# Every third step's table rows evicted by VectorE, in the front of a graph network kernel

## The chip, the cores and the metric

The kernel runs on one core of a Trainium2 chip. TensorE (PE) multiplies matrices into PSUM, VectorE (DVE) and ScalarE (ACT) read PSUM and SBUF, GpSimd (POOL) works on SBUF, and SyncE (SP) here only issues DMAs. Each engine takes its own instructions in order and waits on semaphores. The metric is the device time of one execution in microseconds, the median of several runs.

## The reference, cut to what matters

12500 nodes of 128 values, 200000 edges. Each node row is normalized, cut at zero and multiplied by a linear map; the edges gather rows of that result, weigh them by functions of their length and add them up at their destination.

```python
h = jnp.maximum(_layernorm(x, axis=-1), 0.0)
# inside _L0_gnn_ref(h, node_vec1, ...):
l1_s, l1_v = fctp(x_s, x_v, lin1_ws, lin1_wv, MUL)   # s = xs @ ws * a * inv, v likewise
gs = l1_s[edge_src]
gv = l1_v[edge_src]
...
return concatenate([sc_s + alpha * l2_s, sc_v + alpha * l2_v])
x = x + that
```

The change lies in the computing of `l1_s` and `l1_v`, for all nodes, before the first edge is touched.

## The kernel before

The program has three parts with a barrier of all engines between them: the **front**, which computes the table of all 12500 rows in DRAM (`lin_table`) from which the edges gather; the **edge loop**, 65 rounds of four groups of 768 edges; and the output. Only the front is touched.

The front runs over 98 blocks of 128 nodes, four to a step (`NB`), so 24 whole steps (`STEPS`) and step 24 with the two blocks left. A step n passes through all engines:

- SyncE loads `xq` for step n (`load_x`, six buffers) and later stores the finished rows (`store`, L250), which come from `lin_out`, three buffers. Between them it issues small loads of the weights (`load_weights`).
- VectorE takes the statistics of the four blocks (`stats`, L434), and joins them to mean and variance (`means`, L440). In every second step it takes the reciprocal of the standard deviation of two steps (`factor`, L446) and multiplies it by the node's attribute (`scale`, L451), which makes `row_scale`.
- GpSimd subtracts the mean (`normalize`, L322), which makes `h`, and in steps 4 to 19 clears a piece of `agg` behind it.
- TensorE turns `h` (`turn`, L388) into `psT`; ScalarE copies that to `hT` with the cut at zero (`copy_hT`, L357); TensorE multiplies by the weights into `psN` (`product`, L395), which has two buffers.
- ScalarE evicts `psN` to `lin_out` (`evacuate`, L365): four activations of one block each, every block times its column of `row_scale`. It also takes the square roots for `std` (L349), for two steps at a time.

The orders are written out by hand, per engine. ScalarE's round n is: the root for the pair n/2 + 1 (n even), `copy_hT(n + 1)`, `evacuate(n)`. The root for steps n and n + 1 needs the means of both, so in round 6, for instance, it needs the means of step 9. TensorE's round n is `turn(n + 1)`, `product(n)`; the product waits until `psN`'s buffer, of step n - 2, has been evicted. VectorE's round n is `stats(n)`, `factor(n/2 - 1)` (n even), `means(n)`, `scale(n/2 - 1)` (n even). So VectorE may run about four steps ahead of ScalarE, and `factor` holds it there.

Beside the steps VectorE has other work in the same queue: in rounds 10, 12 and 14, behind the step's own, `windows(0)` to `windows(2)` (from L462), which look for the smallest and largest destination of each group of edges; and behind the last step `places` (from L491) and some closing work (to L562) for the edge loop.

The front ends when SyncE has seen all stores land (L312) and all engines have met at the barrier (L237).

Of the kernel before, what the change touches and what calls it, by code (L numbers as in the profile page):

```python
# [36 lines left out]
P = 128  # L37
# [44 lines left out]
def at_least(eng, sem, value):  # L82

    if not isinstance(value, int) or value > 0:
        eng.wait_ge(sem, value)


def gnn_kernel(nc, x, src, dst, sh, dist, node_vec, sc_ws, sc_wv, lin1_ws, lin1_wv,
# [41 lines left out]
    with ExitStack() as top:  # L130
# [33 lines left out]
        with ExitStack() as st:  # L164
# [3 lines left out]
            def sem(name):  # L168
                return st.enter_context(nc.semaphore(name))
# [45 lines left out]
            attr_zeroed, weights_zeroed, filled, shaped, iotas = (  # L215
                sem("attr_zeroed"), sem("weights_zeroed"), sem("filled"), sem("shaped"), sem("iotas"))
            mean_kept = sem("mean_kept")
            agg_zero, windows_set = sem("agg_zero"), sem("windows_set")
            bn_done, mean_ready, std_ready, rstd_ready, scale_set = (
                sem("bn_done"), sem("mean_ready"), sem("std_ready"), sem("rstd_ready"), sem("scale_set"))  # L220
# [8 lines left out]
            CLEAR_POOL = AGG * 3 // 4  # L229
            PIECES = 16  # L230
            PAIRS_1 = -(-(STEPS + 1) // 2)

            def pair_cols(m):

                return slice(2 * m * NB, min(2 * (m + 1) * NB, NBLK))

            with nc.Block() as block:  # L237
                @block.sync
                def _(sp):
# [5 lines left out]
                                sp.dma_start(xq[0:REST_ROWS[r], n % XB, r], rest_rows(x, r)).then_inc(x_in[n % XB], 16)  # L245

                    def store(n):
                        sp.wait_ge(evacuated, n + 1)
                        if n < STEPS:
                            sp.dma_start(node_rows(lin_table, n), lin_out[:, n % OB]).then_inc(lin_stored[n % OB], 16)  # L250
                        else:
                            for r in range(REST):
                                sp.dma_start(rest_rows(lin_table, r), lin_out[0:REST_ROWS[r], n % OB, r]).then_inc(lin_stored[n % OB], 16)
# [89 lines left out]
                @block.scalar  # L343
                def _(act):
                    def sqrt(m):

                        act.wait_ge(mean_ready, min(2 * m + 2, STEPS + 1))
                        cols = pair_cols(m)
                        act.activation(std[:, cols], mean_all[:, cols, 1], ACT.Sqrt, bias=eps[:, 0:1]).then_inc(std_ready, 1)  # L349

                    def copy_hT(n):

                        if n <= STEPS:
                            act.wait_ge(transposed, n + 1)
                            if n >= HB:
                                act.wait_ge(lin_done, n - HB + 1)
                            act.activation(hT[:, n % HB, 0:blocks(n) * P], psT[:, n % 2, 0:blocks(n) * P], ACT.Relu).then_inc(hT_ready, 1)  # L357

                    def evacuate(n):
                        act.wait_ge(lin_done, n + 1)  # L360
                        act.wait_ge(scale_set, n // 2 + 1)
                        at_least(act, lin_stored[n % OB], 16 * (n // OB))
                        for k in range(blocks(n)):
                            blk = n * NB + k
                            last = act.activation(lin_out[:, n % OB, k, :], psN[:, n % 2, k, :], ACT.Copy, scale=row_scale[:, blk:blk + 1])  # L365
                        last.then_inc(evacuated, 1)

                    act.wait_ge(filled, 1)
                    sqrt(0)
                    copy_hT(0)  # L370
                    for n in range(STEPS + 1):
                        if n % 2 == 0 and n // 2 + 1 < PAIRS_1:
                            sqrt(n // 2 + 1)
                        copy_hT(n + 1)
                        evacuate(n)
                        if n in (3, 5, 7):
                            b, rows = (n - 3) // 2, group_blocks()[(n - 3) // 2][1]
                            act.wait_ge(dst_in[b], 16)
                            act.activation(dst_f[0:rows, b, :], dst_i[0:rows, b, :], ACT.Copy).then_inc(dst_real, 1)

                @block.tensor
                def _(pe):
# [7 lines left out]

                    def product(n):
                        pe.wait_ge(hT_ready, n + 1)
                        at_least(pe, evacuated, n - 1)
                        for k in range(blocks(n)):
                            last = pe.matmul(psN[:, n % 2, k, :], hT[:, n % HB, k * P:(k + 1) * P], w_lin1[:], start=True, stop=True)  # L395
                        last.then_inc(lin_done, 1)
# [32 lines left out]
                def _(dve):  # L429
# [18 lines left out]
                    def scale(m):  # L448

                        dve.wait_ge(rstd_ready, m + 1)  # L450
                        dve.tensor_tensor(row_scale[:, pair_cols(m)], rstd[:, pair_cols(m)], attr_lin[:, pair_cols(m)], ALU.mult).then_inc(scale_set, 1)  # L451

                    def windows(b):

# [77 lines left out]
                    for n in range(2, STEPS + 1):  # L532
# [3 lines left out]
                        means(n)  # L536
                        if n % 2 == 0:
                            scale(n // 2 - 1)
                        if n == 8:
                            dve.tensor_copy(iota1[:], iota_i[:]).then_inc(const_step, 1)  # L540
                            dve.wait_ge(const_step, 2)
# [7 lines left out]
                            widest_span()  # L549
                    factor(PAIRS_1 - 1)  # L550
                    scale(PAIRS_1 - 1)
                    places()
                    near_turns()
                    dve.wait_ge(mean_ready, STEPS + 1)
# [804 lines left out]
```

## Time and profile before

| | us |
|---|---|
| median of 3 runs | 2078.52 (2077.29 to 2079.92) |
| the profiled execution | 2077.13 |
| its span in the trace | 2075.2 |
| of it the front, to the first instruction of ScalarE behind the barrier | 69.0 |
| ScalarE's evictions in the front, 98 activations | 28.4 busy |
| ScalarE's copies to `hT` in the front | 15.4 busy |
| VectorE's statistics and means in the front | 30.0 busy |

In the timelines each row has the start in us, the time in us from the first start to the last end of the merged instructions, the engine, the line, the operation, what is written and read, the count, and in square brackets the idle time of that engine just before and what ended it. A row with an engine that ends in q is of its queue, as SPq for the issuing of DMAs. A product of four blocks shows as eight matmuls. In the groups by line the columns after the count are busy us, mean ns of one, and idle us before them with what ended it.

### The profile page before, as it was taken

The numbers are of one execution on the slowest core, as the hardware profiler recorded it, in microseconds if no ns is written. First come the engines' busy times: TensorE is split into PE (matmuls) and PEld (weight loads), VectorE is DVE, ScalarE is ACT, GpSimd is POOL, SyncE is SP. The second block draws the span as 40 slices with busy tenths as digits, with TensorE's granted clock in tenths as the row PEclk, the third lists the DMA queues.
The fourth block names the chain that finished last, engine by engine and source line by source line (L and its number), as shares of the span: only waits on it lengthen the run. The fifth ranks groups of instructions, "written<-read, shape, count | busy, mean of one in ns | idle before, by whom it ended". The sixth has DMA issues, their size and how long they took to land. (4 is left out here: it accounts for less than half of the span.)

```text
span 2075.2 us, 42789 instructions
## 1 busy us (share of the span) xinstructions
PE 1791.7 (86%) x9991; PEld 1217.4 (59%) x9991; DVE 1660.9 (80%) x4500; ACT 1121.9 (54%) x3242; POOL 1517.7 (73%) x1619
## 2 busy tenths in 40 slices
PE   6599989988998898889888888898988898889883
PEld 6466666666665666556556555565655555556552
DVE  8688888878888888878777877877787878788877
ACT  6565655555555656544444555454545544555545
POOL 5577777777777777777777777777777777777770
PEclk9799999999999989999899989989998999998996
DMA  7433232323223232222222222222222222222224
GB/s 220 110 70 66 64 69 66 69 64 68 66 63 68 66 70 63 60 56 60 58 59 56 59 59 57 58 59 58 57 59 59 58 58 59 59 58 58 59 59 131
DMA packets 334451, 142.05 MB, mean 68 GB/s; under 512 B 249827, under 2 KB 308892, under 8 KB 334428
## 3 DMA queue, kind: packets, MB, share of 16 engines
q0 software_dynamic: 50016, 102.51, 18.9%
q1 hardware_dynamic: 284412, 39.28, 11.6%
q8 instruction: 8, 0.13, 0.0%
q14 instruction: 15, 0.12, 0.0%
HBM read 127.87 MB, written 13.75 MB: 68 GB/s over the span
## 5 line engine op out<-in xcount | busy, mean ns | idle before, releaser
L795 POOL DMA_INDIRECT lin_g<-lin_table,src_ix x1563 | 1482.3, 948 | 486.7 <-issue 476.0
L965 ACT ACTIVATE lin_sh<-lin_g,meta 128x128 f32<-128x128 f32 x1563 | 484.4, 389 | 197.6 <-DMA lin_g<-lin_table,src_ix 196.9
L840 PE MATMUL ps_w<-w,h 128*128 128x256 f32 x1566 | 488.9, 457 | 5.9 <-DVE msg L1169 3.3
L852 PE MATMUL ps_near<-msg,onehot 128*64 128x257 f32 x3126 | 423.3, 407 | 0.0
L1138 DVE TENSOR_TENSOR lin_sh<-lin_g,ps_meta 128x576 f32<-128x576 f32 (+1 forms) x261 | 196.4, 753 | 278.1 <-DMA lin_g<-lin_table,src_ix 277.4
L840 PEld LDWEIGHTS ps_w<-w,h 128*128 128x128 f32 x1566 | 374.1, 272 | 51.0 <-ACT h L954 11.4
L864 PE MATMUL ps_sums<-far_hot,near_sums 128*128 128x128 f32 x1044 | 203.8, 323 | 204.8 <-DVE agg L1196 204.1
L864 PEld LDWEIGHTS ps_sums<-far_hot,near_sums 128*128 128x128 f32 x1044 | 153.2, 211 | 366.0 <-issue 365.1
L852 PEld LDWEIGHTS ps_near<-msg,onehot 128*64 128x64 f32 x3126 | 213.2, 145 | 180.8 <-issue 110.2
L820 PE MATMUL ps_h<-rbf,w 32*128 32x192 f32 x1044 | 240.0, 349 | 18.6 <-DVE rbf L1125 18.0
L947 ACT ACTIVATE h<-ps_h 128x384 f32<-128x384 f32 x261 | 127.8, 490 | 214.4 <-PE ps_h L820 214.1
L830 PE MATMUL ps_h<-h,w 64*64 64x384 f32 x1044 | 226.4, 510 | 0.0
L976 ACT ACTIVATE sumT<-ps_sums 128x256 f32<-128x256 f32 x261 | 100.3, 384 | 232.3 <-PE ps_sums L864 212.9
L1164 DVE TENSOR_TENSOR msg<-lin_sh,ps_w 128x576 f32<-128x576 f32 (+1 forms) x261 | 195.3, 748 | 33.9 <-PE ps_w L840 15.3
L1155 DVE TENSOR_REDUCE dot<-lin_sh 128x192 f32<-128x576 f32 (+1 forms) x261 | 210.1, 805 | 0.0
L972 ACT ACTIVATE near_sums<-ps_near 128x257 f32<-128x257 f32 x261 | 98.7, 378 | 190.5 <-PE ps_near L852 189.6
L1174 DVE TENSOR_TENSOR msg<-w_s,ps_meta 128x576 f32<-128x576 f32 (+1 forms) x261 | 193.7, 742 | 0.0
L820 PEld LDWEIGHTS ps_h<-rbf,w 32*128 32x128 f32 x1044 | 162.7, 185 | 38.5 <-issue 22.0
L954 ACT ACTIVATE h<-ps_h 128x384 f32<-128x384 f32 x261 | 128.3, 491 | 75.1 <-PE ps_h L830 73.4
L1196 DVE SCALAR_TENSOR_TENSOR agg<-ps_sums,at_lo,agg 128x130 f32 x261 | 90.7, 348 | 66.6 <-PE ps_sums L874 66.2
L1152 DVE TENSOR_TENSOR onehot<-iota,ps_meta 128x384 f32<-128x384 f32 (+1 forms) x261 | 142.2, 545 | 0.0
L872 PEld LDWEIGHTS ps_sums<-near_sums,far_hot 128*128 128x128 f32 x522 | 77.6, 188 | 103.3 <-issue 102.0
(150 smaller groups left out, 1905.4 us busy)
## 6 DMA issues: line engine op xcount, KB each, us to landing
lin_g<-lin_table,src_ix POOLq DMA_INDIRECT x1563
dist_in<-in_edge_weight SPq DMA_DIRECT2D x67, 96.0 KB
xq<-in_x SPq DMA_DIRECT2D x24, 256.0 KB, 3.6
lin_table<-lin_out SPq DMA_DIRECT2D x24, 256.0 KB, 3.0
x_in<-in_x SPq DMA_DIRECT2D x24, 256.0 KB
out_dram<-skip SPq DMA_DIRECT2D x24, 256.0 KB
src_ix<-in_src SPq DMA_DIRECT2D x268, 3.0 KB, 4.4
meta<-in_edge_attr SPq DMA_DIRECT2D x264, 12.0 KB
```

The source lines that it names most:

```text
L795: pool.indirect_dma_start(lin_g[rows, u, t, :], None, lin_table, bass.IndirectOffsetOnAxis(ap=src_ix[rows, u, col:col + 1], axis=0)).then_ ...
L820: mm = pe.matmul(ps_h1[:, part * SEG:(part + 1) * SEG], w1[rows, 2 * k + part, :], rbf[rows, :], start=True, stop=True)
L830: mm = pe.matmul(ps_h2[lo:lo + HID, 0:UNIT], w2[lo:lo + HID, lo:lo + HID], h1[lo:lo + HID, k % 2, :], start=True, stop=True)
L840: mm = pe.matmul(ps_w[:, 2 * j * P:(2 * j + 2) * P], cols[:, j, :], w3[:], start=True, stop=True)
L852: mm = pe.matmul(ps_near[half * NEAR:(half + 1) * NEAR, 0:MSG + 1], onehot[:, u % 2, t, :], msg[:, u % 2, t, :], start=(j == 0), stop=(j = ...
L864: mm = pe.matmul(ps_sumT[:, c * P:(c + 1) * P], near_sums[:, u % 2, c * P:(c + 1) * P], far_hot[:, u, :], start=True, stop=True)
L965: last = act.activation(lin_sh0[:, u % 2, j, :], lin_g[:, u, j, :], ACT.Copy, scale=meta[:, u, harm_col(j):harm_col(j) + 1])
L1138: dve.tensor_tensor(lin_sh[:, h], lin_v(u)[:, h], sh_vec(u)[:, h], ALU.mult).then_inc(lin_sh_ready, 1)
L1152: dve.tensor_tensor(onehot[:, u % 2, h], iota1[:, 0:NEAR].unsqueeze(1).to_broadcast([P, TILES, NEAR])[:, h], ps_key(u).unsqueeze(2).to_bro ...
L1155: dve.tensor_reduce(dot[:, h], lin_sh[:, h].rearrange("p t m c -> p t c m"), AX_X, ALU.add).then_inc(dot_ready, 1)
L1164: dve.tensor_tensor(o10[:, h], scaled[:, h, MUL:].rearrange("p t (m c) -> p t m c", m=3), spread_m(w_part(2))[:, h], ALU.mult).then_inc(o1 ...
L1174: dve.tensor_tensor(o01[:, h], spread_m(w_s[:])[:, h], sh_vec(u)[:, h], ALU.mult).then_inc(msg_ready, 1)
```

## The change

`by_dve(n)` chooses the steps 2, 5, 8, 11, 14, 17, 20 and 23. For these ScalarE leaves the eviction out of its round. VectorE does it in its round n + 3, behind that round's means and `scale`: one product of `psN`'s four blocks with `row_scale`'s four columns spread over 128 elements each. It waits for the product, the scale and the store that last used the buffer of `lin_out`. Step 23 has no round n + 3; its eviction stands behind the last `scale` and ahead of `places`. TensorE and SyncE wait, by `wait_evicted`, on a semaphore of the engine that evicts the step.

```diff
+            def by_dve(n):
+                return n % 3 == 2 and 0 <= n < STEPS
+            def wait_evicted(eng, n):
+                if n >= 0:
+                    mine = sum(by_dve(k) for k in range(n + 1))
+                    eng.wait_ge(evicted_dve if by_dve(n) else evacuated, mine if by_dve(n) else n + 1 - mine)
...
                     def store(n):
-                        sp.wait_ge(evacuated, n + 1)
+                        wait_evicted(sp, n)
...
                         copy_hT(n + 1)
-                        evacuate(n)
+                        if not by_dve(n):
+                            evacuate(n)
...
                     def product(n):
                         pe.wait_ge(hT_ready, n + 1)
-                        at_least(pe, evacuated, n - 1)
+                        wait_evicted(pe, n - 2)
...
+                    def evict(n):
+                        dve.wait_ge(lin_done, n + 1)
+                        dve.wait_ge(scale_set, n // 2 + 1)
+                        at_least(dve, lin_stored[n % OB], 16 * (n // OB))
+                        scaling = row_scale[:, n * NB:(n + 1) * NB].unsqueeze(2).to_broadcast([P, NB, DIM])
+                        dve.tensor_tensor(lin_out[:, n % OB], psN[:, n % 2], scaling, ALU.mult).then_inc(evicted_dve, 1)
...
                         if n % 2 == 0:
                             scale(n // 2 - 1)
+                        if by_dve(n - 3):
+                            evict(n - 3)
...
                     factor(PAIRS_1 - 1)
                     scale(PAIRS_1 - 1)
+                    for n in range(STEPS - 2, STEPS):
+                        if by_dve(n):
+                            evict(n)
                     places()
```

Where it moves instructions, in the order of the program. First VectorE in its rounds 8 and 9, before:

```order
L434 BN_STATS bn<-xq 128x6 x4
L446 RECIPROCAL rstd<-std 128x8
L440 BN_AGGR mean_all<-bn 128x2 x4
L451 TENSOR_TENSOR row_scale<-rstd,attr_lin 128x8
L540 CAST iota<-iota_i 128x128
L542 TENSOR_SCALAR harmonic<-harmonic_i 128x1
L544 TENSOR_SCALAR per_turn<-harmonic 128x1
L545 RECIPROCAL per_harmonic<-harmonic 128x1
L434 BN_STATS bn<-xq 128x6 x4
```

and after:

```order
L446 BN_STATS bn<-xq 128x6 x4
L458 RECIPROCAL rstd<-std 128x8
L452 BN_AGGR mean_all<-bn 128x2 x4
L463 TENSOR_TENSOR row_scale<-rstd,attr_lin 128x8
L471 TENSOR_TENSOR lin_out<-psN,row_scale 128x512
L562 CAST iota<-iota_i 128x128
L564 TENSOR_SCALAR harmonic<-harmonic_i 128x1
L566 TENSOR_SCALAR per_turn<-harmonic 128x1
L567 RECIPROCAL per_harmonic<-harmonic 128x1
L446 BN_STATS bn<-xq 128x6 x4
```

The eviction of step 5 has come in ahead of a few small constants and the statistics of step 9. Next VectorE in round 14, where `windows(2)` begins behind the scale, before:

```order
L434 BN_STATS bn<-xq 128x6 x4
L446 RECIPROCAL rstd<-std 128x8
L440 BN_AGGR mean_all<-bn 128x2 x4
L451 TENSOR_TENSOR row_scale<-rstd,attr_lin 128x8
L462 TENSOR_REDUCE near<-dst_f 8x2
L466 SCALAR_TENSOR_TENSOR inside<-dst_f 8x768
```

and after:

```order
L446 BN_STATS bn<-xq 128x6 x4
L458 RECIPROCAL rstd<-std 128x8
L452 BN_AGGR mean_all<-bn 128x2 x4
L463 TENSOR_TENSOR row_scale<-rstd,attr_lin 128x8
L471 TENSOR_TENSOR lin_out<-psN,row_scale 128x512
L482 TENSOR_REDUCE near<-dst_f 8x2
L486 SCALAR_TENSOR_TENSOR inside<-dst_f 8x768
```

The eviction of step 11 now stands between the scale and the whole of `windows(2)`. Last VectorE behind its last step, where `places` begins, before:

```order
L440 BN_AGGR mean_all<-bn 128x2 x2
L451 TENSOR_TENSOR row_scale<-rstd,attr_lin 128x8
L446 RECIPROCAL rstd<-std 128x2
L451 TENSOR_TENSOR row_scale<-rstd,attr_lin 128x2
L491 CAST base_i<-psW 128x264
L493 TENSOR_SCALAR off_i<-base_i 128x264
```

and after:

```order
L452 BN_AGGR mean_all<-bn 128x2 x2
L463 TENSOR_TENSOR row_scale<-rstd,attr_lin 128x8
L458 RECIPROCAL rstd<-std 128x2
L463 TENSOR_TENSOR row_scale<-rstd,attr_lin 128x2
L471 TENSOR_TENSOR lin_out<-psN,row_scale 128x512
L511 CAST base_i<-psW 128x264
L513 TENSOR_SCALAR off_i<-base_i 128x264
```

The eviction of step 23 stands ahead of all the closing work.

## Rows read from the trace of the kernel before

**Rows 1.** Stretches: us, busy PE, PEld, DVE, ACT, POOL, clock, DMA share, GB/s.

```profile
25.70:42.00 16.30, 10.98 (x77) 9.91 (x75) 15.82 (x77) 10.53 (x35) 8.22 (x12) 0.90 0.82 225
42.00:58.00 16.00, 14.66 (x106) 13.41 (x106) 10.44 (x74) 13.46 (x45) 11.67 (x14) 0.89 0.64 180
```

**Rows 2.** Groups by line, ScalarE, 0 to 140 us: the eviction of before.

```profile
L365 ACT ACTIVATE lin_out<-psN,row_scale 128x128 f32<-128x128 f32 x98 | 28.4, 396 | 4.5 <-DMA lin_table<-lin_out 2.5 <-PE psN L395 2.0
```

**Rows 3.** Groups by line, VectorE, the whole span, shapes kept apart.

```profile
L1164 DVE TENSOR_TENSOR msg<-lin_sh,ps_w 128x576 f32<-128x576 f32 x260 | 194.8, 749 | 33.9 <-PE ps_w L840 15.3 <-issue 11.5 <-ACT lin_sh L965 6.9
L1166 DVE TENSOR_TENSOR msg<-lin_sh,ps_w 128x192 f32<-128x192 f32 x260 | 90.3, 347 | 0.0
L1184 DVE TENSOR_TENSOR skip<-rows_in,x_in 128x512 f32 x24 | 16.4, 684 | 0.0
```

**Rows 4.** Timeline from 18.9 to 25.9 us, steps 3 to 10.

```profile
19.00 1.14 ACT L365 ACTIVATE lin_out<-psN,row_scale 128x128 f32<-128x128 f32 x4 [1.50 <-DMA lin_table<-lin_out]
...
21.46 0.14 DVE L451 TENSOR_TENSOR row_scale<-rstd,attr_lin 128x8 f32<-128x8 f32 x1
...
21.60 1.59 PE L395 MATMUL psN<-w_lin,hT 128*128 128x128 f32 x8 [1.88 <-ACT hT L357]
...
22.85 0.38 DVE L440 BATCH_NORM_AGGREGATE mean_all<-bn 128x2 f32<-128x6 f32 x4
...
24.99 0.31 ACT L349 ACTIVATE std<-mean_all,eps 128x8 f32<-128x8 f32 x1
...
25.75 0.95 DVE L462 TENSOR_REDUCE near<-dst_f 128x2 f32<-128x768 f32 x1
```

**Rows 5.** Timeline from 26 to 42 us, steps 8 to 14.

```profile
27.45 1.16 PE L395 MATMUL psN<-w_lin,hT 128*128 128x128 f32 x8
...
28.57 0.87 DVE L434 BATCH_NORM_STATS2 bn<-xq 128x6 f32<-128x128 f32 x4
...
29.47 0.38 DVE L440 BATCH_NORM_AGGREGATE mean_all<-bn 128x2 f32<-128x6 f32 x4
...
30.98 0.94 DVE L462 TENSOR_REDUCE near<-dst_f 128x2 f32<-128x768 f32 x1
...
35.03 0.30 ACT L349 ACTIVATE std<-mean_all,eps 128x8 f32<-128x8 f32 x1 [1.81 <-DVE mean_all L440]
...
35.87 2.08 PE L395 MATMUL psN<-w_lin,hT 128*128 128x128 f32 x8 [2.04 <-ACT hT L357]
...
36.14 0.93 DVE L462 TENSOR_REDUCE near<-dst_f 8x2 f32<-8x768 f32 x1
```

**Rows 6.** Timeline from 42 to 58 us, steps 12 to 20.

```profile
45.11 1.51 PE L395 MATMUL psN<-w_lin,hT 128*128 128x128 f32 x8
...
51.21 1.06 PE L395 MATMUL psN<-w_lin,hT 128*128 128x128 f32 x8
...
53.32 0.32 ACT L349 ACTIVATE std<-mean_all,eps 128x8 f32<-128x8 f32 x1
...
56.63 1.15 ACT L365 ACTIVATE lin_out<-psN,row_scale 128x128 f32<-128x128 f32 x4 [0.99 <-DMA lin_table<-lin_out]
```

**Rows 7.** Timeline from 56 to 69 us, the end of the front.

```profile
61.50 0.42 DVE L491 CAST base_i<-psW 128x264 int32<-128x264 f32 x1
...
61.74 2.02 PE L395 MATMUL psN<-w_lin,hT 128*128 128x128 f32 x12 [0.33 <-ACT hT L357]
...
64.99 1.54 SPq L253 DMA_DIRECT2D lin_table<-lin_out  x2
...
65.66 0.18 DVE L557 COPY w_sc<-w_sc_m 128x32 f32<-128x32 f32 x1 [0.38 <-DMA w_lin<-in_lin_wv]
...
66.57 0.28 DVE L562 TENSOR_SCALAR w<-w 128x256 f32<-128x256 f32 x1
...
68.99 1.28 ACT L934 ACT_TABLE_LOAD   x1 [4.40 <-PEq L237]
```

**Rows 8.** Waits of SyncE's DMA queue, 0 to 69 us: us, times, longest.

```profile
SPq L312 <- DMA lin_table<-lin_out: 1.3, 1, 1.3
```

More of the change, by code:

```diff
@@ L217, in gnn_kernel @@
             mean_kept = sem("mean_kept")
+            evicted_dve = sem("evicted_dve")
             agg_zero, windows_set = sem("agg_zero"), sem("windows_set")
```

## The prediction

> **What bounds the kernel now.** I read the page first, to see how much of the span the front can be. It is the part up to the barrier behind which ScalarE's first instruction of the edge loop starts, at 69 us of 2075.2. Everything that the change touches lies ahead of that barrier, so the question is by how much the barrier moves; the edge loop and the output behind it keep their time. Then I read the timeline of the front engine by engine, and the busy times of its stretches.
>
> Two regimes follow each other. From 25.7 to 42 us VectorE is busy 15.82 of 16.30 us and ScalarE 10.53 [rows 1]: here the three `windows` blocks lie between the statistics, and ScalarE sits idle until VectorE's means are there, 1.81 us before 35.03 for instance [rows 5]. From 42 to 58 us ScalarE is the fullest of the two, 13.46 of 16.00 against VectorE's 10.44 [rows 1], and VectorE is ahead. Before 25.7 ScalarE also leads, but it has been held by a store: the eviction of step 3 waited 1.50 us for a DMA until 19.00 [rows 4]. The front ends with SyncE, which waits 1.3 us for the last store after issuing it [rows 7, 8].
>
> So ScalarE's relief is worth something only outside the middle stretch, and whatever VectorE gets inside it moves the end at full price.
>
> **The change part by part.** It does what it says: the order of the instructions has eight products of 128x512 on VectorE (steps 2, 5, 8, 11, 14, 17, 20, 23) and 32 activations fewer on ScalarE. The 98 activations were busy 28.4 us [rows 2], 0.29 us each, so ScalarE is freed of 8 x 4 x 0.29 = 9.3 us, 1.16 us a step.
>
> *The price of one eviction on VectorE.* No row shows this product before. The same operation reading PSUM takes 0.347 us at 192 elements and 0.749 us at 576; one of 512 elements from SBUF takes 0.684 us [rows 3]. Between the PSUM ends a straight line gives 0.347 + 0.402 x 320/384 = 0.68 us at 512. I take 0.70 with the hand-over by semaphore; the ends for the range are 0.35 and 0.75.
>
> *What it queues behind.* VectorE takes its instructions in order, and the eviction of step n stands behind the means of step n + 3. It waits for the product of step n on TensorE. While it waits, everything behind it on VectorE stands still: the statistics and means of step n + 4, on which GpSimd's subtraction and ScalarE's square roots wait, and at steps 8 to 14 the `windows` blocks.
>
> *Term A, step 5, up to the first windows block.* VectorE is through with `row_scale` at 21.46 + 0.14 = 21.60, but the product of step 5 runs from 21.60 to 23.19 [rows 4]. That product does not come sooner by the change: the eviction of step 3 is still ScalarE's and still held by the store until 19.00, and what step 2 saved is lost in that wait. So VectorE stands until 23.2 and evicts until 23.9. From the end of `row_scale` to the end of the means of step 9 it took 23.23 - 21.60 = 1.63 us; now they end at 25.55, 2.3 us later. Most of this is slack, since VectorE then waited for the square root at 24.99 [rows 4]. Now that root waits for the means, and VectorE has the statistics and means of step 10 still to do, 0.87 us and 0.38 us, 1.28 us from the start of the one to the end of the other by the pair at 28.57 and 29.47 [rows 5]: 25.55 + 1.28 = 26.8 against 25.75 for the first reduction of the block [rows 4]. **+1.0 us.**
>
> *Term B, step 8.* It stands behind the means of step 11, which started at 29.47. The product of step 8 was done by 27.45 + 1.16 = 28.6 [rows 5], so there is no wait even with both shifted, but VectorE is the full engine: **+0.7 us**, and the second block starts at 30.98 + 1.7.
>
> *Term C, step 11.* It stands behind the means and `row_scale` of step 14, directly ahead of the third block, which started at 36.14 [rows 5]. The product of step 11 hangs on the means of step 13 over the root (35.03) and `hT`, and ran 35.87 to 37.95 [rows 5]: VectorE arrives 1.8 us before its end, stands, and then evicts. 1.8 + 0.7 = **+2.5 us**. The eight matmuls took 2.08 us here, after 2.04 us of idle time, and 1.16 us at step 8 [rows 5]; if they take 1.16 us the term is 1.6. The third block and all that follows is then late by 1.0 + 0.7 + 2.5 = 4.2 us.
>
> *Term D, 42 to 60 us.* Here ScalarE is relieved of steps 14, 17, 20 and 23, 4.6 us in all. I expect little of it back, because VectorE loses its lead in the same places. The product of step 14 ends at 45.11 + 1.51 + 4.2 = 50.8, that of step 17 at 51.21 + 1.06 + 4.2 = 56.5 [rows 6]. Behind the second, VectorE evicts until 57.2 and has the means of step 21 at 57.2 + 1.28 = 58.5; the root that needs them was at 53.32 [rows 6], so it is 5.1 us late, more than 4.2. After it ScalarE has the room to win: its wait of 0.99 us for a store at 56.63 [rows 6] goes, and step 20 is no longer its own. I take back that wait and a third of step 20's 1.16 us, 1.4 us: the lateness is 3.7 us at the last steps, **-0.5 us** against 4.2. The ends: +0.9 with nothing back, -4.6 if VectorE never holds anyone.
>
> *Term E, the tail.* The eviction of step 23 stands ahead of VectorE's closing work, which before ran beside the last products, from 61.50 to 66.57 + 0.28 = 66.85, with 0.38 us of waiting in it [rows 7], so 4.97 us. The two last products ran from 61.74 and took 2.02 us; that of step 23 is the first eight of the twelve matmuls and ends near 62.9. With 3.7 us on it VectorE evicts from 66.6 to 67.3 and closes at 67.3 + 4.97 = 72.3. SyncE's end was 64.99 + 1.54 + 1.3 = 67.8 [rows 7, 8], now 71.5 with the same 3.7. VectorE is last by 0.8 us, where it had 1.0 us to spare: **+0.8 us**.
>
> The edits at nothing: the second semaphore for SyncE's stores and TensorE's products costs no time of its own, since each still waits for one count; that cover is the in-order queue of stores, and where VectorE's eviction is late (steps 5, 11) the loads behind the store on SyncE are late too, but they are six steps ahead. GpSimd's queue has nothing moved.
>
> Sum: 4.2 - 0.5 + 0.8 = **+4.5 us**. The profiled execution took 2077.13 us (its span 2075.2 and 1.9 around it), which gives 2081.6. The median of the runs is 1.4 us above that execution; with it I forecast **2083.0 us**.
>
> **The rivals.**
> *The relief comes through (faster).* If VectorE finds each product done, the freed 9.3 us count, less the two evictions in VectorE's own stretch, 1.4 us: 7.9 us gained, 2078.5 - 7.9 = 2070.6. For it: ScalarE is full in the last stretch. Against it: the rows of terms A and C show VectorE arriving 1.6 and 1.8 us before the product. It decides from the point where VectorE reaches the eviction later than the product's end. The Trainium skill, TensorEngine Tiling (Array Packing), section PSUM Bottleneck, advises to use both ScalarE and VectorE to evacuate PSUM; by that rule this rival would be the forecast, while the trace here shows VectorE full where a part of the evictions goes.
> *The last stretch pays the stall back (no change).* Terms A to C hold, but after 42 us ScalarE's 4.6 us come back in full and the tail stays hidden: 4.2 - 4.6 = -0.4, 2078.1. A milder form, half of it back and step 11's product at 1.16 us, gives 4.2 - 0.9 - 2.3 + 0.8 = +1.8, 2080.3. For it: ScalarE's share there [rows 1]. Against it: the root of term D.
> *Each stand feeds the next (slower still).* TensorE, idle while VectorE stands, takes 2.08 instead of 1.16 us also for steps 8, 14 and 17, and VectorE waits for each: 4.5 + 2 x 0.9 = +6.3, 2084.8.
>
> **How the numbers follow.** Forecast, +3 to +6: 0.60. Payback, -1 to +3: 0.27. Stand feeds stand, over +6: 0.07. Relief comes through: 0.06. A measurement of this kernel can tell about 0.2%, 4.2 us, from no change, and the forecast sits just above that bound: of its 0.60 I count 0.45 as slower by over 0.2% and 0.15 within it. So slower 0.45 + 0.07 = 0.52; same 0.15 + 0.27 + 0.01 = 0.43; faster 0.05. The range runs from the payback's milder form less the scatter of the runs (2079.6) to the third rival and as much above it (2086.2); below it lie some 0.15, above it 0.05.
>
> **What would show it.** In the profile after, VectorE's product into `lin_out` should show idle time ended by TensorE's `psN`, some 10 us over the eight, the largest ahead of the third `windows` block, which starts near 40.4; the edge loop's first instruction on ScalarE should start near 73.5 instead of 68.99 [rows 7]; VectorE's last instruction of the front should end after SyncE's last store has landed. The edge loop should take the same time. I am wrong if the eviction waits for nothing (relief), if it takes over 1 us itself (a price none of the rows shows), or if the front is shorter than 68 us.

## The result and the profile after

The changed kernel took 2083.53 us, the median of 9 runs (2081.72 to 2085.05), the kernel before 2077.53 us in 9 runs beside it (2075.11 to 2080.9). The ratio is 1.0027, with a 95% interval of 1.0019 to 1.0035. That is slower by 6.0 us by the medians and by 5.6 by the ratio, and the forecast was 2083.0. The profiled execution took 2081.72 us, its span is 2079.9. The total came as forecast; a part of it came from a place that the prediction had excluded, and most of what follows is about that place.

The first view answers to [rows 1 and 2]: the two stretches, and the groups that write `lin_out` from 0 to 140 us. Columns are those of [rows 1]; in a group they are busy time, mean ns and idle time before it.

```profile
25.70:42.00 16.30, 10.38 (x72) 9.34 (x71) 15.15 (x69) 7.65 (x23) 8.41 (x12) 0.90 0.78 214
42.00:58.00 16.00, 13.38 (x98) 12.56 (x99) 12.07 (x83) 10.92 (x34) 11.23 (x14) 0.89 0.59 165
...
L376 ACT ACTIVATE lin_out<-psN,row_scale 128x128 f32<-128x128 f32 x66 | 18.9, 375 | 4.8 <-PE psN L407 2.9 <-DMA lin_table<-lin_out 1.6
L471 DVE TENSOR_TENSOR lin_out<-psN,row_scale 128x512 f32<-128x512 f32 x8 | 5.5, 688 | 9.3 <-PE psN L407 9.3
```

ScalarE is relieved as the change says (98 activations became 66, 28.4 us became 18.9), but TensorE did no more for it in either stretch (busy 10.38 us for 10.98, and 13.38 for 14.66). VectorE's eviction takes 0.69 us, and 9.3 us of idle time stand before the eight of them, ended by TensorE. The timeline of the front, which answers to [rows 4 to 7]:

```profile
22.28 0.69 DVE L471 TENSOR_TENSOR lin_out<-psN,row_scale 128x512 f32<-128x512 f32 x1 [1.21 <-PE psN L407]
25.75 0.94 DVE L482 TENSOR_REDUCE near<-dst_f 128x2 f32<-128x768 f32 x1
29.68 0.66 DVE L471 TENSOR_TENSOR lin_out<-psN,row_scale 128x512 f32<-128x512 f32 x1
31.50 0.94 DVE L482 TENSOR_REDUCE near<-dst_f 128x2 f32<-128x768 f32 x1
36.17 1.16 PE L407 MATMUL psN<-w_lin,hT 128*128 128x128 f32 x8 [2.61 <-ACT hT L368]
37.37 0.69 DVE L471 TENSOR_TENSOR lin_out<-psN,row_scale 128x512 f32<-128x512 f32 x1 [0.84 <-PE psN L407]
37.98 0.93 DVE L482 TENSOR_REDUCE near<-dst_f 8x2 f32<-8x768 f32 x1
47.76 0.69 DVE L471 TENSOR_TENSOR lin_out<-psN,row_scale 128x512 f32<-128x512 f32 x1 [2.35 <-PE psN L407]
55.10 0.30 ACT L360 ACTIVATE std<-mean_all,eps 128x8 f32<-128x8 f32 x1 [1.88 <-DVE mean_all L452]
62.46 2.02 PE L407 MATMUL psN<-w_lin,hT 128*128 128x128 f32 x12 [0.35 <-ACT hT L368]
63.66 0.69 DVE L471 TENSOR_TENSOR lin_out<-psN,row_scale 128x512 f32<-128x512 f32 x1 [1.34 <-PE psN L407]
65.72 0.99 SPq L264 DMA_DIRECT2D lin_table<-lin_out  x2
68.87 0.29 DVE L587 TENSOR_SCALAR w<-w 128x256 f32<-128x256 f32 x1
70.02 1.28 ACT L959 ACT_TABLE_LOAD   x1 [4.88 <-PEq L248]
```

The stands of VectorE before the evictions, the late third block (37.98 against 36.14), ScalarE's root that waits for VectorE's means (55.10), and the closing work behind the last eviction are all there. But the front is only 1.0 us longer in this execution (70.02 against 68.99). The rest of the 4.7 us between the two spans lies behind the barrier. The gathers show most of it: one row each from the line view of the kernel before and after, with count, least, median and largest duration in ns, and the start of the first and the last.

```profile
L795 POOL DMA_INDIRECT lin_g<-lin_table,src_ix x1563: 925/945/1274, 69.8 to 2027.0; - x196
```

```profile
L820 POOL DMA_INDIRECT lin_g<-lin_table,src_ix x1563: 922/944/1359, 70.8 to 2030.6; - x196
```

From the first gather's start to the last one's it is 1957.26 us before and 1959.85 after. The 1563 gathers follow each other at 1.25 us, in both kernels, and set the pace of the edge loop. A round is 24 gathers. Of those that came late, by over 0.05 us (39 before, 45 after), six lie in round 0 and nearly all others in rounds 3 to 25, where VectorE also sums the skip rows. One such round, of before:

```profile
256.62 0.39 PE L874 MATMUL ps_sums<-w_lin,sumT 128*128 128x64 f32 x2
257.16 0.35 DVE L1196 SCALAR_TENSOR_TENSOR agg<-ps_sums,at_lo,agg 128x130 f32 x1 [0.84 <-PE ps_sums L874]
257.56 0.94 POOL L795 DMA_INDIRECT lin_g<-lin_table,src_ix  x1 [0.30 <-issue]
258.35 0.68 DVE L1184 TENSOR_TENSOR skip<-rows_in,x_in 128x512 f32 x1
258.81 1.05 POOL L795 DMA_INDIRECT lin_g<-lin_table,src_ix  x1 [0.30 <-issue]
```

and the same round of after:

```profile
258.16 0.39 PE L899 MATMUL ps_sums<-w_lin,sumT 128*128 128x64 f32 x2
258.83 0.35 DVE L1221 SCALAR_TENSOR_TENSOR agg<-ps_sums,at_lo,agg 128x130 f32 x1 [0.96 <-PE ps_sums L899]
259.05 0.95 POOL L820 DMA_INDIRECT lin_g<-lin_table,src_ix  x1 [0.30 <-issue]
260.02 0.69 DVE L1209 TENSOR_TENSOR skip<-rows_in,x_in 128x512 f32 x1
260.30 1.22 POOL L820 DMA_INDIRECT lin_g<-lin_table,src_ix  x1 [0.30 <-issue]
```

The sum (both operands in SBUF) still runs when the next gather begins, and that gather takes 1.05 or 1.22 us instead of 0.945. It is as if the gather stood still from 0.126 us after its start until the sum ends: 258.35 + 0.68 - 258.81 - 0.126 = 0.10 us, and 260.02 + 0.69 - 260.30 - 0.126 = 0.28 us, which is what the two took too long. Over all 45 sums in three traces (before, after, and the longer program below) whose next gather took over 1.02 us, the point worked out in this way lies 0.123 to 0.131 us into it, with two exceptions, both of before, where another instruction of VectorE held the gather longer. The Trainium skill, SBUF — State Buffer, section "SBUF: two separate sides", says that a VectorE operation with two SBUF inputs and a GpSimd operation that reads SBUF exclude each other, and that whichever starts first has the ports for its whole instruction. The trace agrees for the gather that waits for the sum, with these numbers. It does not show the other side: the 24 sums of before took 0.679 to 0.714 us, though most of them began while a gather was running.

The sum is not the only one that holds gathers. The same reckoning fits, to some 0.01 us, gathers behind VectorE's `frac<-far,turn_half` (two operands in SBUF) and behind `far<-far` (one operand and the result in SBUF). The sum accounts for 1.9 and 2.5 us of lengthened gathers in the two traces of before and for 4.8 in each of the two of after; all other holds in rounds 0 to 25 together are 4.0 to 4.9 us in either kernel.

In the changed kernel the sum starts later in the gather's period (0.97 us behind the gather's start here, 0.79 before), so it holds the next one longer. The row ahead shows where that begins: the accumulation started 0.15 us after TensorE's last product ended before (256.62 + 0.39 to 257.16), and 0.28 us after (258.16 + 0.39 to 258.83). Between the two lies only VectorE's register instruction (0.069 us), and the pause behind its end is 0.049 us in the median of before and 0.173 in the median of after. No line of the edge loop was changed. What differs for VectorE is that its program ahead of the loop is longer: 8 products and 8 separate waits, 16 instructions.

So two theories stood for the added 6.0 us. **Front and hold:** the front costs 2 to 3 us by the predicted stands, and the gathers, held longer because VectorE's loop lies 16 instructions later, cost the rest. **Front alone:** all comes from the front, and the edge loop differs only by chance or by what the front leaves behind.

### The profile page after: what moved, and what is told of

Its sections match the earlier page's. It is cut to its first block and busy times, and to the rows that moved or that the text cites. A ratio compares the mean times of both kernels' runs of the same rounds, so it can differ in the third digit from the quotient of the medians.

```text
span 2079.9 us, 42765 instructions
## 1 busy us (share of the span) xinstructions
PE 1775.3 (85%) x9991; PEld 1207.5 (58%) x9991; DVE 1663.8 (80%) x4508; ACT 1111.7 (53%) x3210; POOL 1520.1 (73%) x1619
## 5 line engine op out<-in xcount | busy, mean ns | idle before, releaser
L889 PE MATMUL ps_sums<-far_hot,near_sums 128*128 128x128 f32 x1044 | 198.4, 317 | 222.2 <-DVE agg L1221 221.4
L889 PEld LDWEIGHTS ps_sums<-far_hot,near_sums 128*128 128x128 f32 x1044 | 148.9, 206 | 384.5 <-issue 383.6
```

Source lines behind the costliest of these rows:

```text
L889: mm = pe.matmul(ps_sumT[:, c * P:(c + 1) * P], near_sums[:, u % 2, c * P:(c + 1) * P], far_hot[:, u, :], start=True, stop=True)
```

## The experiments

Each ratio is to the kernel before as it ran beside that kernel. Each trace is of one execution, and the edge start alone scatters by 1.5 us with the front of before and by 2.2 with the changed one, so a table with all of them stands first. "Third block" and "edge start" are the starts of the third `windows` block and of ScalarE's first instruction of the edge loop; "gathers" is from the first one's start to the last one's, "pause" the median pause between the register instruction and the accumulation ahead of the sum. In the expectations the share rounds are rounds 0 to 25, `skip_sum` is the sum of the skip rows, and the gap is the pause (at 0.12 and 0.24 us with the register instruction counted in).

| kernel | median us | ratio (95%) | third block | edge start | gathers | pause ns |
|---|---|---|---|---|---|---|
| before | 2077.53 | | 36.14 | 68.99 | 1957.3 | 49 |
| same_before | 2077.29 | 0.9996 (0.9987 to 1.0005) | 35.69 | 68.57 | 1958.0 | 49 |
| after | 2083.53 | 1.0027 (1.0019 to 1.0035) | 37.98 | 70.02 | 1959.9 | 173 |
| same_after | 2083.52 | 1.0027 (1.0018 to 1.0036) | 39.29 | 72.15 | 1961.0 | 173 |
| sum_from_psum_before | 2072.7 | 0.9972 (0.9962 to 0.9983) | 35.20 | 68.51 | 1953.5 | 49 |
| sum_from_psum_after | 2075.6 | 0.9991 (0.9982 to 1.0) | 38.59 | 70.40 | 1952.2 | 172 |
| longer_program_before | 2080.31 | 1.0016 (1.0006 to 1.0025) | 35.32 | 67.50 | 1959.1 | 173 |
| longer_program_after | 2084.61 | 1.0036 (1.0024 to 1.0048) | 39.46 | 72.19 | 1961.2 | 49 |
| evictions_one_step_later | 2080.2 | 1.0015 (1.0006 to 1.0024) | 35.72 | 69.38 | 1961.5 | 173 |
| late_evictions_alone | 2077.45 | 1.0002 (0.9993 to 1.0011) | 35.92 | 67.60 | 1956.9 | 49 |
| early_evictions_alone | 2078.49 | 1.0004 (0.9995 to 1.0013) | 37.64 | 68.66 | 1957.4 | 49 |
| sum_in_place_before | 2072.96 | 0.9979 (0.9970 to 0.9988) | 35.39 | 67.80 | 1952.7 | 49 |
| longer_program_sum_in_place | 2073.81 | 0.9981 (0.9972 to 0.9990) | 35.35 | 69.04 | 1953.3 | 172 |
| late_evictions_sum_in_place | 2073.88 | 0.9983 (0.9974 to 0.9992) | 35.38 | 69.14 | 1953.9 | 49 |

**same_before and same_after.** Both kernels again, for a second trace of each.

> The kernel before, unchanged, as a second look. The first pair of profiles put only 1.0 us of the 4.7 us between them into the front (first instruction of the edge loop on ScalarE at 68.99 and 70.02); 2.6 us lie between the first and the last gather and 1.1 us behind it. Theory 1, the sum of two SBUF operands of the share rounds (skip_sum) delays the next gather, by how much hangs on when in the gather's 1.25 us it starts: this run shows again some 6 to 8 us of gathers over 1.25 us, all in rounds 3 to 25. Theory 2, chance of the one execution: the surplus of the gathers differs from the first look by 3 us or more. Time as before, within 1 us.

> The changed kernel, unchanged, as a second look. Theory 1: front at 70.0 +- 0.5 again, surplus of the gathers again near 10 us against 7, time +4 to +6 us against before. Theory 2 (chance): surplus anywhere from 5 to 11 us, and time against before nearer to +1 us.

The times repeated. The front of same_after did not stay at 70.0 +- 0.5: its edge start is 72.15. Over the two traces of each kernel the change adds 2.3 us up to the edge start, 2.8 us from the first gather to the last and 0.45 us behind it, 5.5 in all, which is the difference of the mean spans. The part in the gathers is not chance of one execution: rounds 0 to 25 took 785.3 and 786.5 us before, 788.2 and 788.6 after.

**sum_from_psum_before and sum_from_psum_after.** In both kernels the sum takes its first operand from PSUM, which leaves the scaling of the skip rows by `row_scale` out of the result.

```diff
-last = dve.tensor_tensor(skip[...], rows_in[:].rearrange("p b d -> p (b d)"),
+last = dve.tensor_tensor(skip[...], ps_skip[:, 0:NB * P],
                          x_in[:].rearrange("p b d -> p (b d)"), ALU.add)
```

> The kernel before with one edit in the edge loop: skip_sum takes its first operand from PSUM (ps_skip) and not from SBUF (rows_in); the scaling by row_scale is thereby left out of the result. The instruction is as long as before, some 0.7 us. Theory 1 (two SBUF operands hold up the gather): the long gathers of rounds 3 to 25 go, 4 to 6 us faster than before. Theory 2 (the long gathers have another cause): no change within 1 us.

> The changed kernel with the same edit of skip_sum. Theory 1: its long gathers go too, and what is left between the two kernels with this edit is the front alone, +1 to +2 us. Theory 2: the changed kernel stays 4 to 6 us behind the kernel before with the same edit.

Both got faster, by 4.9 and 7.9 us, and the difference between them fell from 6.0 to 2.9 us. The gather behind the sum took 0.944 us in the median in either, though the pause is 0.172 us in the changed one. So some 3 us of the 6.0 hang on the sum's hold of the gathers, and 2.9 do not; for these, the front, 1 to 2 had been expected.

**longer_program_before and longer_program_after.** Sixteen stores of one column to a spare tile behind VectorE's last instruction of the front.

```diff
 dve.tensor_scalar(w3[:], w3[:], float(HID ** -0.5), None, ALU.mult).then_inc(const_step, 1)
+for k in range(16):
+    dve.memset(spare[:, k:k + 1], 0.0)
```

> The kernel before, with 16 tiny stores to a spare tile behind VectorE's last instruction of the front: VectorE's program gets 16 instructions longer, as the change makes it, and no work of the front or of the edge loop moves (VectorE ends the front 2.1 us before ScalarE's first instruction of the edge loop, which is the room for them). Theory 1 (the sum of the skip rows runs some 0.12 us later in the gathers' period because the loop's code lies elsewhere): the first accumulation then stands 0.24 us behind its register instructions instead of 0.12, the sum starts some 7.12 to 7.13 us or more behind the round's first gather by the same step as in the changed kernel, the share rounds take some 788 us instead of 785 to 786.5, and the time is 2.5 us over that of before, ratio 1.0012. Theory 2 (the sum is late because of what the front leaves behind, not of the program's length): the gap stays 0.12 us, the share rounds take 785 to 786.5 us, ratio 1.0000 within 0.0008.

> The changed kernel with the same 16 tiny stores at the same place: its edge loop's code lies 32 instructions behind that of the kernel before. Theory 1 (place of the code): the gap ahead of the first accumulation is another than 0.24 us if the effect goes by the place within some block of code, and the share rounds then move from 788.4 toward 785.9 us, the time by up to 2.5 us below the changed kernel's (ratio to before 1.0015); if the code's place does not come back to a good one, it stays at 1.0028. Theory 2 (what the front leaves behind): share rounds 788 to 789 us, ratio 1.0027 to 1.0032, the front up to 0.5 us longer if the stores are not covered.

The kernel before, with nothing moved but the length of VectorE's program, is 3.0 us slower, ratio 1.0016, and its front is not longer (67.50). A round of it reads like one of after; the accumulation starts 0.28 us behind the product's end:

```profile
254.83 0.39 PE L877 MATMUL ps_sums<-w_lin,sumT 128*128 128x64 f32 x2
255.50 0.35 DVE L1199 SCALAR_TENSOR_TENSOR agg<-ps_sums,at_lo,agg 128x130 f32 x1 [0.93 <-PE ps_sums L877]
255.76 0.94 POOL L798 DMA_INDIRECT lin_g<-lin_table,src_ix  x1 [0.31 <-issue]
256.69 0.69 DVE L1187 TENSOR_TENSOR skip<-rows_in,x_in 128x512 f32 x1
257.01 1.19 POOL L798 DMA_INDIRECT lin_g<-lin_table,src_ix  x1 [0.30 <-issue]
```

That shows the cause of the pause: it was made by the program's length alone. The size is less certain: the trace has 1.3 us more in rounds 0 to 25 than the two of before, the timings 3.0 with an interval of 1.2 to 5.2. The changed kernel with 16 more came back to a pause of 49 ns, and rounds 0 to 25 to 786.3 us, as one reading of theory 1 allowed; but the total did not fall. The rounds behind took 1174.8 us, where all the other traces have 1171.0 to 1172.4, with 29 late gathers there instead of 1 to 10. What holds these is the same kind of collision with other instructions: behind round 25, `frac<-far,turn_half` lengthened 10 gathers by 1.8 us in all and `far<-far` 22 by 1.6, where before has 0.2 and 0.1 us. Here is one of each. By the reckoning above they are held for 1527.84 + 0.34 - 1527.88 - 0.126 = 0.17 and 1887.50 + 0.25 - 1887.51 - 0.126 = 0.11 us, and their 1.12 and 1.06 us are longer than the usual 0.945 by as much:

```profile
1527.84 0.34 DVE L1140 TENSOR_TENSOR frac<-far,turn_half 128x192 f32<-128x192 f32 x1
1527.88 1.12 POOL L823 DMA_INDIRECT lin_g<-lin_table,src_ix  x1 [0.30 <-issue]
...
1887.50 0.25 DVE L1132 TENSOR_SCALAR far<-far 128x192 f32<-128x192 f32 x1
1887.51 1.06 POOL L823 DMA_INDIRECT lin_g<-lin_table,src_ix  x1 [0.30 <-issue]
```

Why VectorE and the gathers meet there in this kernel alone is not shown.

**evictions_one_step_later.**

```diff
-if by_dve(n - 3):
-    evict(n - 3)
+if by_dve(n - 4):
+    evict(n - 4)
 ...
-for n in range(STEPS - 2, STEPS):
+for n in range(STEPS - 3, STEPS):
```

> The changed kernel, with each eviction on VectorE one step later in its order (behind the means of step n+4 instead of n+3, step 20's behind step 23's loads at the end). Theory 1 (the front lost its 2.2 us because VectorE stands before the evictions until TensorE's product is there, and statistics, square roots and window blocks wait behind it): the stands of VectorE on TensorE (9.3 us in all in the changed kernel) shrink below 4 us, the third window block starts nearer to 36.1 than to 38.0 us, ScalarE begins the edge loop at 68.7 to 69.5 us instead of 70.0 to 72.2, and the time falls by 1.5 to 2.5 us, ratio 1.0015 to 1.0020. Rival (TensorE, which needs the buffer of step n for step n+2, and SyncE's stores wait longer instead): the stands go from VectorE to TensorE, ScalarE begins the edge loop at 70 us or later, ratio 1.0025 or more.

The waits of VectorE on TensorE's `psN` (engine, line, who ended it, us in total, times, longest), of the changed kernel and of this one:

```profile
DVE lin_out L471 <- PE psN L407: 9.3, 7, 2.3
```

```profile
DVE lin_out L471 <- PE psN L407: 2.6, 2, 2.1
```

The stands fall from 9.3 to 2.6 us, the third block is back at 35.72, the edge start at 69.38, and the time falls by 3.3 us (1.5 to 2.5 expected, by the ratio 2.5), as the theory of the stands had it. What is left, 2.9 us over before, is what the longer program alone cost (3.0); the pause is 173 ns here too, and rounds 0 to 25 take 789.6 us. The last eviction still stands 2.08 us in the tail.

**late_evictions_alone and early_evictions_alone.** Only steps 14 to 23, or only steps 5 to 11, go to VectorE. Step 2 is in neither.

```diff
-return n % 3 == 2 and 0 <= n < STEPS
+return n % 3 == 2 and 12 <= n < STEPS     (late)
+return n % 3 == 2 and 4 <= n < 12         (early)
```

> The changed kernel with VectorE evicting steps 14, 17, 20 and 23 alone; steps 2, 5, 8 and 11 go back to ScalarE. My prediction put 4.2 us of the loss ahead of the third window block (steps 5, 8, 11), took 0.5 us back behind it and 0.8 us in the closing work (step 23). By it the window blocks come as in the kernel before (25.6, 30.7, 35.9 us), the root that ended the shortage of rows comes near 53.3 us, ScalarE begins the edge loop at 69.5 to 69.8 us, and the ratio is 1.0003 to 1.0006 without the edge loop's share, and 1.0012 to 1.0015 with it, if the program's length makes it. Rival (the late evictions carry the loss, by the square roots that wait for VectorE at 55 us): the edge loop begins at 70.5 us or later, ratio 1.0020 or more.

> The changed kernel with VectorE evicting steps 5, 8 and 11 alone; the other steps go to ScalarE. VectorE's program is about 6 instructions longer than before, of the kind that left the gap ahead of the accumulation at 49 ns when it was 8, so the edge loop should take what it takes before. Theory (the front's loss comes ahead of the third window block, from the statistics that wait behind these three evictions): third window block at 37.5 to 39.5 us, ScalarE's first instruction of the edge loop 2 to 3 us behind that of the kernel before (68.5 in the mean), gap 49 ns, share rounds 785 to 786.5 us, ratio 1.0010 to 1.0016. Rival (the freed ScalarE makes good the stall when it keeps the later evictions itself, or the two halves only lose together): ratio within 0.0005 of 1.

The late ones alone cost nothing (ratio 1.0002); their edge start, 67.60, came earlier than the 69.5 to 69.8 that were expected. The early ones alone delay the third block as predicted, to 37.64, but the expected 2 to 3 us at the edge start did not come: 68.66 us, ratio 1.0004, which is the rival's case. (In this trace the steps ran some 0.7 us ahead already at 20 us, so its edge start alone would flatter it.) These rows of early_evictions_alone show the delay and its end, the third block, a root and the edge start; in the changed kernel the same root started at 55.10, after 1.88 us of waiting for VectorE's means.

```profile
37.64 0.93 DVE L482 TENSOR_REDUCE near<-dst_f 8x2 f32<-8x768 f32 x1
...
54.59 0.32 ACT L360 ACTIVATE std<-mean_all,eps 128x8 f32<-128x8 f32 x1
...
68.66 1.28 ACT L959 ACT_TABLE_LOAD   x1 [3.78 <-PEq L248]
```

Without evictions of its own behind 42 us VectorE is ahead again and the root waits for nobody. In late_evictions_alone the same root waited 2.21 us for VectorE's means, but there was no delay ahead of it, and it started at 52.71. So it looks as if the front's loss were no sum over steps: the early evictions make a delay, and the late ones take away the slack that would have paid most of it back. Two things limit this: the medians put the early ones 0.9 us over before, inside the interval of the ratio, and no run has both halves without step 2.

**The sum in place.** ScalarE scales the skip rows in PSUM, the sum reads them there, and TensorE's next transposes wait for the sum.

```diff
-at_least(pe, sc_scaled, i)
+at_least(pe, skip_ready, i)
 ...
-last = act.activation(rows_in[0:rows, b, :], ps_skip[0:rows, b * P:(b + 1) * P], ACT.Copy,
+last = act.activation(ps_skip[0:rows, b * P:(b + 1) * P], ps_skip[0:rows, b * P:(b + 1) * P], ACT.Copy,
 ...
-last = dve.tensor_tensor(skip[...], rows_in[:].rearrange("p b d -> p (b d)"),
+last = dve.tensor_tensor(skip[...], ps_skip[:, 0:NB * DIM],
```

> The kernel before, in which ScalarE scales the skip rows in place in PSUM and VectorE's sum reads them from there, so that the sum has one operand in SBUF; TensorE's next transposes into that PSUM tile wait for the sum. Theory (the sum with two SBUF operands holds up the gather behind it): the gather behind the sum takes 0.94 to 0.95 us, the gathers longer than 1.3 us from start to start fall to some 20, the time falls by 4 to 5 us as with the sum that read unscaled rows, ratio 0.9975 to 0.9980. Rival (ScalarE's write into PSUM or TensorE's longer wait costs the gain): ratio 0.999 or more.

> The kernel before with the 16 tiny stores behind the front's last VectorE instruction, and the sum in place. The stores alone made 1.0016, with the gap ahead of the accumulation at 173 ns. Theory (the longer gap costs time because the sum then holds up the gather longer): the gap is 173 ns again, the gather behind the sum takes 0.94 to 0.95 us, and the time is within 1.5 us of the kernel with the sum in place alone. Rival (the gap costs time by itself, or something else in the loop is moved): 2.5 us or more above that kernel.

> Steps 14, 17, 20 and 23 evicted by VectorE, all others by ScalarE, and the sum in place. Theory (late evictions cost nothing in the front, and the sum's hold on the gathers is gone): the time of the kernel with the sum in place alone, less up to 1 us, 2071.5 to 2073.5 us, ratio 0.9972 to 0.9982: the fastest of all if the late evictions give the front anything. Rival (the two don't add): above 2075 us.

sum_in_place_before is faster than the kernel before by 4.6 us and than the changed one by 10.6. Late gathers fell to 21. With the 16 stores added the pause is 172 ns again, but the time rises by 0.85 us only, where it had been 3.0, and the intervals of the two ratios overlap: the pause costs, for the most part, through the sum's hold. The late gathers that are left stand behind other instructions, `frac<-far,turn_half` above all. A round of longer_program_sum_in_place, with the sum as late as in after (0.94 us behind the gather's start) and the next gather at its usual length:

```profile
258.13 0.94 POOL L798 DMA_INDIRECT lin_g<-lin_table,src_ix  x1 [0.30 <-issue]
258.15 0.34 DVE L1199 SCALAR_TENSOR_TENSOR agg<-ps_sums,at_hi,agg 128x130 f32 x1
259.07 0.69 DVE L1187 TENSOR_TENSOR skip<-ps_skip,x_in 128x512 f32 x1
259.38 0.94 POOL L798 DMA_INDIRECT lin_g<-lin_table,src_ix  x1 [0.30 <-issue]
```

The late evictions add nothing to it: 2073.88 us, 0.4 above the upper end of what was expected; it shows no gain over 2072.96, and the intervals of the two ratios overlap.

## Why the prediction was right, and where it was not

The forecast was +4.5 us, all of it in the front. Measured were +6.0: about 3 in the front and about 3 in the edge loop. The first by the edge starts (four traces with the whole change: 70.02, 72.15, 70.40, 72.19, mean 71.2; six with the front of before: 68.99, 68.57, 68.51, 67.50, 67.80, 69.04, mean 68.4; difference 2.8), by the pair with the sum from PSUM (2.9) and by evictions_one_step_later, which has little more than the longer program's cost left (2.9 against 3.0); the second by the same pair and by the longer program.

- **The price of an eviction** was 0.70, and 0.69 us is what it took. That the evictions queue behind the means of step n + 3 and VectorE stands there was right: 9.3 us in the first trace, 11.0 in same_after, where some 10 were forecast. It was shown by evictions_one_step_later.
- **Terms A to C.** By the same four and six traces the first block is late by 0.8 (forecast 1.0), the second by 0.7 more (0.7), the third by 1.8 more (2.5): 3.3 for 4.2. Term C was mis-sized by the product of step 11, which took 1.16, 1.93, 1.26 and 2.08 us in the four traces; the term was 1.3, 2.1, 1.4 and 2.2. The forecast took the 2.08 of [rows 5] and named 1.6 for a product of 1.16. Both lengths occur in either kernel, and they go by TensorE's granted clock during the product, the last figure but two in these rows of before and same_before (0.50 is 1.2 GHz, 1.00 is 2.4):

```profile
35.87:37.95 2.08, 2.08 (x9) 2.08 (x10) 2.08 (x7) 1.47 (x5) 2.08 (x4) 0.50 0.52 148
```

```profile
35.42:36.58 1.16, 1.16 (x10) 1.16 (x11) 1.16 (x7) 1.16 (x5) 1.16 (x3) 1.00 0.76 220
```

TensorE had been idle for 2.04 us just before in both, so the idle time that the prediction named beside the 2.08 does not tell which of the two it will be. Four of the six traces with the front of before have 1.16, so the row that the forecast read was not the usual one. In the changed kernel VectorE waits for this product. The granted clock was 0.95 and 0.87 in the two traces with the early edge starts (70.02, 70.40) and 0.55 and 0.50 in the two with the late ones (72.15, 72.19). The largest stand was not ahead of the third block (0.8 to 1.8 us) but before the eviction of step 14 (2.3 to 2.9).
- **Term D**, -0.5, was -0.9 (the last product of the front is late by 2.4). The root that was to be 5.1 late, 0.9 more than the block, is 3.3 late in the mean, no more than the block. The reason given, that the late evictions take VectorE's lead, fits the two halves alone; that the early ones would cost so little without them was not seen.
- **Term E**: VectorE is last, as said. SyncE's last store lands at 65.72 + 0.99 + 1.3 = 68.0, VectorE ends at 69.16, 1.1 us later (forecast 0.8). From the last product to the edge start the front lost 0.4 more.
- **"The edge loop and the output behind it keep their time"** is the step that failed. It was written because no line of the loop changes and the barrier parts it from the front. It left out that the loop has a collision whose price depends on 0.12 us of phase, and that the length of the program ahead of a loop can move that phase. Nothing in the diff tells it, but the line of the gathers of before, with a largest of 1274 ns against a median of 945, would have shown that the loop isn't steady. The runs put this at some 3 us: 2.8 from the first gather to the last, 2.6 of it held by the sum.

That the total came within 0.5 us is therefore partly luck: the front was put 1.7 us too high, the loop and what follows 3.2 too low, and the base 1.0 too high (the forecast stood on a median of 2078.52, before measured 2077.53). Of the rivals, the relief did not come, and each stand did not feed the next: the products of steps 8 and 17 took 1.16 and 1.06 us in all four traces, and that of step 14 1.59 to 1.92, as in the kernel before (1.13 to 1.92). The sum of that last rival names three steps and adds two, and the low end of the range lies 0.7 us below its rival while the high end lies 1.4 above; the forecast hangs on neither. The last stretch pays most of the stall back where ScalarE keeps its late evictions, as in early_evictions_alone.

What stays open: why 16 more instructions make a pause of 173 ns and 32 more do not, why the gathers of the later rounds in longer_program_after meet `frac` and `far`, and what the eviction of step 2 costs.

## What to carry to other kernels

Giving evictions to a second engine moves work into that engine's queue, where it waits for the producer with everything behind it; look for the point in the queue by which the product is surely done, and for who waits behind, before counting the relief. Read a duration that a forecast rests on in more than one trace, with the granted clock beside it. Slack spent in one stretch is gone in the next: the late evictions alone cost nothing three early ones some 1 us, and all eight together some 3 us in the front. And a loop that is not touched can still change: read the longest of its pacing instructions against the median, find who holds them up, and take that away first, since it is worth more (4.6 us here) than the change and leaves the loop nearly indifferent to what stands ahead of it (0.85 us for the 16 stores instead of 3.0).

## What the runs showed that was not expected

A sum on VectorE with both operands in SBUF stops a gather on GpSimd from 0.126 us after the gather's start until the sum's end; with one operand in PSUM the same sum, 0.68 us as before, stops nothing (the gather behind it takes 0.944 us in the median). Two operands are not needed for it: `far<-far`, with one operand and the result in SBUF, held 22 gathers behind round 25 of longer_program_after in the same way. The pause between VectorE's register instruction and the accumulation ahead of the sum was 49 or 173 ns in the median of the 24 rounds with a sum, by the length of VectorE's program ahead of it: 49 with no instruction added, with 6 or 8 (early and late evictions alone) and with 32, and 172 or 173 with 16, in all fourteen traces. The three other accumulations with `at_lo` in a round kept theirs (56, 80 to 83 and 38 to 40 ns).
